# Masking attention probabilities on GpSimd instead of in TensorE's exponent sum, the result normalised on ScalarE, and the work lists made anew

## The chip, the cores and the metric

The kernel runs on one core of a Trainium2 chip. The metric is the device time of one execution in microseconds; lower is better. The core has TensorE (PE, matrix products), VectorE (DVE), ScalarE (ACT), GpSimd (POOL) and SyncE (SP, which only issues transfers here). Each takes its instructions in the order in which they are written, and waits on semaphores where it needs another's result. GpSimd can't reach PSUM, the memory into which TensorE writes.

## The reference, cut to what matters

The input is `x`, 128 sequences of 128 tokens of 128 features, with an adjacency matrix `adj` (128 x 128, about one entry in eight is not zero).

```python
# layer 0: two graph convolutions, then LSTMs over windows of 1 to 4 tokens
h = relu(adj @ (x @ Wg0 + bg0));  h = relu(adj @ (h @ Wg1 + bg1))
for p in 1, 2, 3, 4:
    last = lstm_last(Wih[p-1], Whh[p-1], ..., windows of p tokens of h)
    h[:, p-1::p] = last                    # the last token of each window
x = layernorm(x + h)
# layer 1: attention with 4 heads of 32, only along edges
q, k, v = split(x @ W)
scores = q @ k.T / sqrt(32) + where(adj == 0, -inf, 0)
x = layernorm(x + softmax(scores) @ v)
```

## The kernel before

The 128 sequences are worked in 8 groups of 16, a group in 4 quads of 4 sequences. A product in float32 precision is made of float16 products of high and low halves (three matmuls, or six where there are two inputs). For each group there is the graph convolution (piece `g`), the recurrence, and the attention. The recurrence has 22 units, A to V; a unit is one time step of one window length for part of the group, and one PSUM bank of 256, 336 or 512 columns per gate. U and V are the last units, and the group's attention needs them.

**The attention of a quad** goes: `o` the hidden state is turned on PE; `y` DVE adds it to `x`; `b` DVE takes the statistics and POOL the inverse root (L672 to L687), `x` POOL normalises (L714); `t` PE turns the result; `q`, `k`, `v` project it. ACT writes the high half of each (L969, L974) and DVE the low half (L1134, L1139). Query and key go through DRAM into stacks. Then for each sequence `s` (L860 to L863): a matmul of the identity with the mask (0 or -1e30) opens the bank, 4 matmuls (one a head) add the scores, and DVE takes the maximum of each row (L1145). `p` and `h` turn the maxima and place them in the stack, so that the second score product has the row maximum subtracted already. `e` (function `expo`, L884 to L887) makes that product, transposed: again the identity times `mask_t` over 512 columns, then 4 matmuls. ACT takes the exponential into `prob_t` (L981), whose upper 16 bits of each word are read as the bfloat16 half `prob_hi`; POOL, or DVE for half of the last group, subtracts to get `prob_lo` (L722, L1126). `m` (L904 to L906) sums values with the probabilities for two sequences, DVE divides (L1173, L1178), POOL adds to the residual (L729). `B` and `r` are the second normalisation: statistics on DVE (L1100), inverse root on POOL, the scaling on POOL (L714). In the last group `O`, `N` stand for `B`'s part on DVE and POOL, and ACT scales with a bias and a factor (L988).

**What sets the order.** Each engine has a written list, `ORDER[engine]`. An entry is group, piece and place: `6e12` is group 6, piece `e`, quad 1, sequence 2; `7cV3` is group 7, gate 3 of unit V; in PE's list the bank follows a slash. While the recurrence of one group runs, the attention of the group before is laid between its gates. A PSUM bank is written again only when it was emptied (`bank_free`), and `prob_t` has one place for each of four sequences.

Of the kernel before, what the change touches and what calls it, by code (L numbers as in the profile page):

```python
# [21 lines left out]
F32 = mybir.dt.float32  # L22
F16 = mybir.dt.float16
BF16 = mybir.dt.bfloat16
ALU = mybir.AluOpType
# [3 lines left out]
P = 128  # L29
# [24 lines left out]
HI_BY_ACT = (256, 336, 512)  # L54


def gates_of(u):
    return (I_, G_, O_) if UNITS[u][1] == 0 else (I_, G_, F_, O_)


def units_before(u):
# [13 lines left out]
        0cH2/3 2g20/6 0cH1/0 0cH3/7 2g21/4 0cM0/5 0cM2/3 2g22/2 0cM1/6 0cM3/0 1cB0/1 2g23/4 1cB2/3 1cB3/2 0cJ0/7
        2g13/6 3g00/5 0cJ2/3 0cJ3/4 0cO0/0 3g01/5 2g30/1 0cO2/3 0cO3/6 1cD0/7 1cD2/2 3g02/3 1cD3/5 2g31/0 1cE0/1
        1cE2/4 1cE3/3 0cL0/2 2g32/6 0cL2/0 0cL1/7 0cL3/4 1cF0/1 2g33/5 1cF2/6 1cF3/0 1cG0/7 3g10/3 1cG2/2 3g11/5
        1cG1/6 1cG3/1 0cN0/4 3g12/3 0cN2/2 0cN1/5 0cN3/0 1cI0/6 1cI2/7 1cI3/3 0cQ0/2 0cQ2/1 0cQ1/5 0cQ3/4 0cP0/7
        0cP2/6 0cP3/1 1cH0/0 1cH2/5 1cH1/2 1cH3/6 1cK0/7 1cK2/5 1cK1/3 1cK3/2 0cS0/0 0cS2/4 0cS1/5 0cS3/1 1cJ0/6
        1cJ2/3 1cJ3/7 0cR0/4 0cR2/5 0cR1/0 0cR3/2 1cM0/3 1cM2/6 1cM1/5 1cM3/1 0cU0/0 0cU2/7 0cU1/4 0cU3/6 1cL0/5  # L80
        1cL2/3 1cL1/7 1cL3/2 0cT0/4 0cT2/0 0cT1/3 0cT3/1 1cO0/7 0o0/5 1cO2/6 0o1/0 1cO3/5 2cA0/6 2cA2/3 2cA3/7
        3g03/4 1cN0/0 1cN2/2 1cN1/3 1cN3/1 0cV0/6 0cV2/2 0cV1/5 0cV3/3 1cQ0/7 1cQ2/0 3g20/2 0t0/4 1cQ1/5 3g21/0
        1cQ3/2 2cB0/1 3g22/4 2cB2/0 0k0/6 2cB3/5 0o3/7 0o2/4 1cP0/3 3g13/0 1cP2/6 0q0/7 1cP3/1 2cC0/4 0t1/6
        2cC2/3 2cC3/5 1cS0/2 3g30/0 1cS2/3 3g23/7 1cS1/1 3g31/0 1cS3/4 2cE0/6 0q1/3 2cE2/7 0v0/0 2cE3/5 1cR0/1
        0s00/2 1cR2/7 0s01/3 1cR1/6 0s02/0 1cR3/2 2cD0/7 3g32/3 2cD2/0 0t2/4 2cD3/5 2cG0/3 3g33/0 0q2/6 0v2/4
        2cG2/7 0k2/1 2cG1/0 0s03/5 2cG3/6 1cU0/2 0v1/7 0h0/4 1cU2/1 4g00/5 0k1/0 1cU1/3 0t3/4 1cU3/7 1cT0/1
        0s20/5 1cT2/6 0s21/3 1cT1/0 4g01/2 1cT3/4 2cF0/6 1o0/5 2cF2/0 1o1/7 2cF3/2 3cA0/1 0s10/3 3cA2/5 0s11/4
        3cA3/0 0s12/7 2cI0/6 0e00/3 2cI2/5 0s13/4 0e01/1 0q3/2 2cI3/3 1cV0/5 0k3/7 1cV2/1 0m00/6 1cV1/4 4g02/0
        0e02/1 1cV3/6 3cB0/7 4g03/0 0h1/1 3cB2/2 4g10/4 3cB3/3 2cK0/5 4g20/2 2cK2/0 4g11/1 1o2/7 2cK1/4 4g12/6
        2cK3/2 3cE0/0 0e10/3 1o3/1 0s30/7 0e11/4 3cE2/6 0e03/5 3cE3/1 0s22/3 4g21/4 2cM0/7 0s23/6 2cM2/5 1t0/2  # L90
        2cM1/3 0m01/4 2cM3/0 1v0/6 0e12/5 1q0/2 0m10/4 2cH0/3 1k0/1 2cH2/5 0h2/7 2cH1/4 0e13/6 2cH3/2 3cC0/1
# [24 lines left out]
        5cK1/2 3t3/6 5cK3/7 4cN0/3 2e21/5 6g31/0 4cN2/1 2e22/2 4cN1/4 2e23/6 4cN3/5 5cM0/0 3s00/7 5cM2/1 3s01/2
        5cM1/4 3s02/6 5cM3/3 4cP0/7 3s03/1 4cP2/5 3v0/2 4cP3/6 3t2/4 5cJ0/0 6g21/1 5cJ2/5 2s33/7 5cJ3/2 4cS0/1
        6g22/7 4cS2/6 2h3/5 4cS1/3 2m20/0 4cS3/6 4cR0/7 3k2/5 4cR2/4 2m21/0 4cR1/2 3q2/3 4cR3/4 5cL0/5 2e30/1
        5cL2/0 6g23/2 5cL1/3 2e31/1 5cL3/7 4cU0/0 7g00/6 4cU2/2 2m30/4 3h0/1 4cU1/3 2e32/5 4cU3/6 5cO0/2 6g32/4
        5cO2/7 3s10/5 5cO3/3 6g33/1 4cT0/0 3e00/4 4o0/7 3e01/2 4o1/5 4cT2/6 3s11/1 4cT1/4 3s12/7 4cT3/3 5cN0/2  # L120
        2e33/5 5cN2/6 3q3/1 5cN1/7 3k3/5 5cN3/4 4cV0/0 3s13/6 4cV2/1 2m31/3 4cV1/7 7g01/5 4cV3/2 5cP0/6 3h1/1
        5cP2/3 7g02/4 3m00/5 3e02/1 5cP3/3 5cQ0/7 3s20/4 5cQ2/6 3s21/1 3e10/5 3s22/0 3s30/4 5cQ1/6 3s31/1 5cQ3/5
        6cA0/3 4o3/0 6cA2/2 4o2/6 6cA3/4 6cC0/7 7g10/1 6cC2/2 3s23/6 6cC3/3 6cB0/5 3e11/2 6cB2/6 7g11/1 6cB3/2
        5cS0/4 7g03/7 5cS2/0 3h2/6 5cS1/1 3m10/5 5cS3/6 6cD0/0 7g12/5 6cD2/2 3e03/1 6cD3/3 6cE0/4 7g13/2 6cE2/5
        7g20/1 6cE3/7 5cU0/6 3e20/0 5cU2/2 3e21/5 5cU1/1 3m01/4 5cU3/3 5cR0/0 3e12/2 5cR2/5 3e13/4 5cR1/1 3v2/6
        5cR3/7 6cG0/5 5o0/2 6cG2/1 3s32/3 6cG1/0 3s33/6 6cG3/4 5cT0/1 7g21/3 5cT2/7 3m11/6 5cT1/0 3e22/5 5cT3/2
        6cF0/3 7g22/7 6cF2/4 3h3/5 5o1/0 6cF3/6 7cA0/1 7g23/7 7cA2/4 3m20/3 7cA3/2 5cV0/5 7g30/4 5cV2/7 3e30/3
        5cV1/6 3v3/1 5cV3/4 4t1/7 7cB0/3 7g31/6 3e23/5 7cB2/2 3e31/1 7g32/0 7cB3/6 6cI0/5 7g33/7 6cI2/1 4t0/0
        6cI3/2 3m21/4 6cH0/3 3e32/1 6cH2/7 5o2/4 6cH1/6 3e33/5 6cH3/1 7cE0/0 3m30/7 7cE2/2 3m31/5 7cE3/6 7cC0/3
# [214 lines left out]
def after(sem, *item):  # L344

    return COUNT[sem][item]

EITHER = {"x1": (("x1_done_pool", "x"), ("x1_done_dve", "x")), "out": (("out_done_pool", "r"), ("out_done_act", "r")),  # L350
          "prob_lo": (("prob_lo_pool", "e"), ("prob_lo_dve", "e")), "root1": (("rstd_done1", "b"), ("rstd_done1", "n"))}


# [860 lines left out]
```

## Time and profile before

| | us |
|---|---|
| median of 3 runs (877.6 to 878.75) | 877.78 |
| the profiled execution, its own time | 875.42 |
| its span from the first to the last instruction | 873.6 |
| PE busy | 831.4 |
| DVE busy | 707.7 |
| ACT busy | 646.7 |
| POOL busy | 425.1 |

The profile counts an engine as busy from an instruction's start to its end; matmuls overlap, so a matmul's duration is longer than the time that it holds PE, and that time is read from the distance between two starts. All durations in the next sections are from this one execution.

### The profile page before, as it was taken

The page shows a single profiled execution, that of the slowest core. Times are in us where ns is not written, and L with a number is a line of the kernel's source. Part 1 is how long each engine was busy: PE and PEld are TensorE (multiplying, and loading weights), DVE is VectorE, ACT ScalarE, POOL GpSimd, SP SyncE. Part 2 cuts the span into 40 slices and gives each one's busy share as a digit, 9 for nine tenths or more (in the row PEclk, how much of TensorE's full clock was granted, in tenths as well). Part 3 has the DMA queues.
Part 4 walks back from the last instruction along what each step waited for, and adds up shares of the span by engine and source line. Part 5 has one row for each costly group of instructions (what it writes and reads, how often), then busy time and mean ns, then how long its engine had stood idle before and what let it go on. Part 6 is the DMA issues. An engine that isn't in the chain of part 4 may idle for free.

```text
span 873.6 us, 21057 instructions
## 1 busy us (share of the span) xinstructions
PE 831.4 (95%) x7856; PEld 615.7 (70%) x7856; DVE 707.7 (81%) x1652; ACT 646.7 (74%) x1321; POOL 425.1 (49%) x954
## 2 busy tenths in 40 slices
PE   6999999999999999999999999999999999997773
PEld 6877777867766778777576788777656677875552
DVE  4767777889887878878888778877888888888984
ACT  4878888888778877888877877888878677763434
POOL 4000000513652426667441437647715767788876
PEclk9999999999999999999999999999999999998886
DMA  8110100233322131212333223101352341531631
GB/s 254 44 33 13 37 1 25 80 101 94 104 74 86 45 103 50 61 35 90 103 110 116 74 68 93 38 17 35 103 158 86 93 130 43 159 116 45 182 110 50
DMA packets 101220, 71.19 MB, mean 81 GB/s; under 512 B 9216, under 2 KB 100224, under 8 KB 101120
## 3 DMA queue, kind: packets, MB, share of 16 engines
q1 hardware_dynamic: 99392, 68.80, 26.5%
q8 instruction: 64, 1.05, 0.5%
q10 hardware_dynamic: 1728, 1.05, 0.4%
q14 instruction: 36, 0.29, 0.1%
HBM read 44.38 MB, written 25.17 MB: 80 GB/s over the span
## 4 chain that ended last, share of the span: by engine, by line
PE 87%; POOL 5%; DMA 2%; DVE 2%; SPq 1%; issue 1%; ACT 1%; ACTq 0%; POOLq 0%; DVEq 0%
PE ps L798 11%; PE ps L799 11%; PE ps L800 11%; PE ps L802 6%; PE ps L804 6%; PE ps L803 6%; PE ps L773 3%; PE ps L775 3%; PE ps L777 3%; PE ps L771 3%; PE ps L863 3%; PE ps L860 3%; PE ps L887 2%; PE ps L884 2%; PE ps L748 2%; PE ps L750 2%
## 5 line engine op out<-in xcount | busy, mean ns | idle before, releaser
L946 ACT ACTIVATE ps<-ps,bias_half 128x256 f32<-128x256 f32 (+2 forms) x448 | 237.0, 537 | 94.9 <-PE ps L804 78.6
L722 POOL TENSOR_TENSOR prob_lo<-prob_t 128x512 f16<-128x512 f32 x120 | 125.6, 1052 | 112.3 <-ACT prob_t L981 112.0
L798 PE MATMUL ps<-state_hi,w_hi 128*128 128x256 f16 (+2 forms) x528 | 162.1, 307 | 0.3 <-ACT gate_g L946 0.3
L800 PE MATMUL ps<-state_lo,w_hi 128*128 128x256 f16 (+2 forms) x528 | 161.5, 306 | 0.0
L799 PE MATMUL ps<-state_hi,w_lo 128*128 128x256 f16 (+2 forms) x528 | 161.4, 306 | 0.0
L672 POOL TENSOR_TENSOR mean_sum<-stats 128x4 f32<-128x4 f32 x56 | 11.6, 207 | 245.2 <-DVE stats L1100 245.2
L946 ACT ACTIVATE gate_g<-ps,bias 128x512 f32<-128x512 f32 (+2 forms) x176 | 100.7, 572 | 31.5 <-PE ps L804 20.1
L1066 DVE SCALAR_TENSOR_TENSOR ps<-ps,tanh_c 128x512 f32<-128x512 f32 (+2 forms) x176 | 95.5, 546 | 31.0 <-ACT tanh_c L956 30.1
L804 PE MATMUL ps<-run_lo,w_hi 128*128 128x256 f16 (+2 forms) x384 | 115.8, 301 | 0.0
L803 PE MATMUL ps<-run_hi,w_lo 128*128 128x256 f16 (+2 forms) x384 | 115.7, 301 | 0.0
L802 PE MATMUL ps<-run_hi,w_hi 128*128 128x256 f16 (+2 forms) x384 | 115.7, 301 | 0.0
L1145 DVE TENSOR_REDUCE row_max<-ps 128x4 f32<-128x512 f32 x128 | 87.0, 685 | 15.8 <-PE ps L863 14.9
L981 ACT ACTIVATE prob_t<-ps 128x512 f32<-128x512 f32 x128 | 75.1, 598 | 33.2 <-PE ps L887 32.7
L714 POOL TENSOR_SCALAR x<-x,minus_mean,rstd 128x128 f32<-128x128 f32 x224 | 98.2, 456 | 1.7
L729 POOL TENSOR_TENSOR x<-mixed,x 128x256 f32<-128x256 f32 x64 | 47.9, 751 | 64.3 <-DVE mixed L1178 64.2
L1048 DVE SCALAR_TENSOR_TENSOR ps<-ps,gate_g 128x256 f32<-128x256 f32 (+2 forms) x128 | 69.7, 546 | 9.9 <-ACT gate_g L946 8.9
L956 ACT ACTIVATE tanh_c<-cell 128x336 f32<-128x336 f32 (+2 forms) x144 | 69.1, 483 | 3.2 <-DVE cell L1060 1.7
L800 PEld LDWEIGHTS ps<-state_lo,w_hi 128*128 128x128 f16 x528 | 51.3, 97 | 24.2
L1031 DVE TENSOR_TENSOR u<-ps,bg 128x512 f32<-128x512 f32 x64 | 43.8, 687 | 24.7 <-PE ps L775 10.2
L798 PEld LDWEIGHTS ps<-state_hi,w_hi 128*128 128x128 f16 x528 | 51.6, 98 | 15.9 <-ACT gate_g L946 0.4
L799 PEld LDWEIGHTS ps<-state_hi,w_lo 128*128 128x128 f16 x528 | 51.8, 98 | 15.0
L687 POOL TENSOR_TENSOR rstd<-var_eps,minus_half 128x4 f32<-128x4 f32 x56 | 56.9, 1015 | 4.4
(115 smaller groups left out, 2221.3 us busy)
## 6 DMA issues: line engine op xcount, KB each, us to landing
x_res<-in_x SPq DMA_DIRECT2D x32, 256.0 KB, 3.0
key_stack<-kept_key_hi SPq DMA_DIRECT2D x64, 128.0 KB, 2.6
query_stack<-kept_query_hi SPq DMA_DIRECT2D x64, 128.0 KB, 2.6
out<-x SPq DMA_DIRECT2D x32, 256.0 KB, 2.4
x_in<-in_x_t SPq DMA_DIRECT2D x29, 256.0 KB, 3.0
kept_key_hi<-key_hi SPq DMA_DIRECT2D x32, 128.0 KB, 1.7
kept_key_lo<-key_lo SPq DMA_DIRECT2D x32, 128.0 KB, 2.1
key_stack<-kept_key_lo SPq DMA_DIRECT2D x32, 128.0 KB, 2.6
```

What stands on the lines that cost most here:

```text
L714: ins = pool.tensor_scalar(x1[:, g % 2, r, :], x1[:, g % 2, r, :], minus_mean[:, i, r:r + 1], rstd[:, i, r:r + 1], ALU.add, ALU.mult)
L722: pool.tensor_tensor(prob_lo[:, b, :, :], prob_t[:, b, :, :], prob_hi[:, b, :, :], ALU.subtract).then_inc(S["prob_lo_pool"], 1)
L798: pe.matmul(o, w_hi[:, 0, w, :], in_hi, start=True, stop=False)
L799: pe.matmul(o, w_lo[:, 0, w, :], in_hi, start=False, stop=False)
L800: mm = pe.matmul(o, w_hi[:, 0, w, :], in_lo, start=False, stop=t == 0)
L802: pe.matmul(o, w_hi[:, 1, w, :], own(run_hi, g, u), start=False, stop=False)
L803: pe.matmul(o, w_lo[:, 1, w, :], own(run_hi, g, u), start=False, stop=False)
L804: mm = pe.matmul(o, w_hi[:, 1, w, :], own(run_lo, g, u), start=False, stop=True)
L946: act.activation(dst, gate_bank(g, u, i), ACT.Tanh, bias=bc[:, w:w + 1], scale=scale).then_inc(S["gate_act"], 1)
L981: act.activation(prob_t[:, b, :, :], bank(g, "e", q, b).rearrange("p (h t) -> p h t", h=HEADS), ACT.Exp, scale=HD ** -0.5).then_inc(S["exp ...
L1066: dve.scalar_tensor_tensor(out=gate_bank(g, u, O_), in0=gate_bank(g, u, O_), scalar=1.0, in1=own(tanh_c, g, u), op0=ALU.add, op1=ALU.mult) ...
L1145: dve.tensor_reduce(row_max[:, q, b:QB * HEADS:QB], bank(g, "s", q, b).rearrange("p (h t) -> p h t", h=HEADS), AX_X, ALU.max).then_inc(S[" ...
```

## The change

In groups 0 to 6 piece `f` takes the place of `e` on POOL: it multiplies the bits of the exponentials, read as 32-bit integers, by 0 or 1 (`edge_t`, from the adjacency), and then subtracts as before. For these 112 sequences PE no longer opens the bank with the mask. Group 7 keeps the mask on PE. In groups 0 to 6 the second scaling (`r`) goes from POOL to ACT, for which POOL makes an offset (`C` in place of `B`). In group 7 the first scaling goes from DVE (L1119) to ACT (`y`). All five lists are made anew; SP's has the same transfers in another order. `GATE_ORDER` and `FORGET_BY_POOL` have values that leave the gates as they were; `cell_forget` on POOL and `GATE_ORDER` are not used by the lists.

```diff
+            def prob_kept(g, q, b):
+                pool.wait_ge(S["expo_done"], after("expo_done", g, "e", q, b))
+                if g == 0:
+                    pool.wait_ge(mask_done, 3)
+                bits = prob_t[:, b, :, :].bitcast(I32)
+                pool.tensor_tensor(bits, bits, edge_t[:, None, :].to_broadcast([P, HEADS, T]),
+                                   ALU.mult).then_inc(S["prob_kept"], 1)
+                pool.wait_ge(S["prob_kept"], after("prob_kept", g, "f", q, b))
+                pool.tensor_tensor(prob_lo[:, b, :, :], prob_t[:, b, :, :], prob_hi[:, b, :, :],
+                                   ALU.subtract).then_inc(S["prob_lo_pool"], 1)
...
-                pe.matmul(o, identb[:], mask_t[:, None, :].to_broadcast([P, HEADS, T]),
-                          start=True, stop=False, skip_group_check=True)
+                masked_here = (g, "f", q, b) not in COUNT.get("prob_kept", {})
+                if masked_here:
+                    pe.matmul(o, identb[:], mask_t[:, None, :].to_broadcast([P, HEADS, T]),
+                              start=True, stop=False, skip_group_check=True)
...
-            def normalise_result(g, q):
-                act.wait_ge(S["offset_done2"], after("offset_done2", g, "N", q))
-                for b in range(QB):
-                    r = q * QB + b
-                    ins = act.activation(x1[:, g % 2, r, :], x1[:, g % 2, r, :], ACT.Identity, bias=offset[:, r:r + 1],
-                                         scale=rstd[:, 1, r:r + 1])
-                ins.then_inc(S["out_done_act"], 1)
+            def normalise(n):
+                def go(g, q):
+                    i = int(n) - 1
+                    sem_name, count = done_by("offset2", g, q) if n == "2" else ("offset_done1", after("offset_done1", g, "n", q))
+                    act.wait_ge(S[sem_name], count)
+                    for b in range(QB):
+                        r = q * QB + b
+                        ins = act.activation(x1[:, g % 2, r, :], x1[:, g % 2, r, :], ACT.Identity,
+                                             bias=offset[:, i, r:r + 1], scale=rstd[:, i, r:r + 1])
+                    ins.then_inc(S["out_done_act" if n == "2" else "x1_done_act"], 1)
...
+                    if piece == "C":
+                        pool.wait_ge(S["rstd_done2"], after("rstd_done2", g, piece, q))
+                        pool.tensor_tensor(offset[:, i, cut], minus_mean[:, i, cut], rstd[:, i, cut],
+                                           ALU.mult).then_inc(S["offset_done2"], 1)
```

Of the lists, the ends that the prediction counts. PE, from the last gate on (bank numbers after the slash):

```diff
-        7cV3/0 6m00/5 6e02/1 6e10/6 6e03/4 6e11/1 7o1/6 6v3/4 6s30/3 6s31/1 6s32/7 6s33/5 6h2/4 6m10/2 6m01/6
-        7o2/3 6e12/1 7o3/4 6e13/7 6e20/0 6h3/2 6e21/5 6m11/3 7t0/1 6e22/7 6e23/2 7v0/0 7k0/5 7q0/6 7t2/4 6m20/7
-        6e30/1 6e31/2 7k2/3 7q2/5 6m21/6 6e32/1 7t1/4 6e33/2 7v2/3 6m30/1 7q1/2 7k1/4 7v1/7 7s00/3 7t3/0 7s01/2
...
+        7cT2/6 6s30/2 7cT1/1 6h2/0 6e12/6 6s31/3 7cT3/2 6s32/6 6e13/3 6s33/0 7o0/7 7o1/6 6m10/0 6e20/3 6e21/1
+        6m11/7 6e22/4 6e23/3 7cV0/1 6h3/6 7cV2/4 7cV1/5 7cV3/3 7t0/2 6m20/0 6e30/6 6e31/4 7q0/5 7k0/1 7t1/2
+        7v0/7 7k1/5 7q1/2 7o2/1 7o3/6 6m21/3 7v1/0 6e32/7 6e33/4 6m30/1 7s00/6 7s01/7 7s02/4 7s03/2 7t2/5 7t3/6
...
```

DVE, around the last low half of unit V (`7jV`):

```diff
-        6s20 7aV 7y0 6s21 7fV 5m31 7b0 5B3 7o0 7dV 6s22 6m00 6v3 6s23 7y1 6s30 7uV 6s31 6p2 7b1 6h2 6s32 7jV
-        6m10 6s33 7y2 6p3 7b2 6h3 7o1 7x0 6m01 7o2 7y3 7t0 7b3 7x2 6m11 7k0 7q0 7t2 6B1 7o3 7x1 7k2 7x3 7t1 6m20
...
+        6m10 6h3 7aV 7fV 7dV 7t0 6m11 6B0 7q0 7uV 7t1 7k0 7jV 6m20 7v0 7y2 7y3 7b2 7b3 7o2 7o3 7q1 7k1 7s00 6m30
+        7v1 7s01 7s02 7s03 7p0 7t2 7h0 7s10 7t3 7s11 7q2 6B1 6m21 7s12 7k2 7s13 7q3 7v3 7p1 6m31 7k3 6B2 7v2 7h1
+        6B3 7s20 7e01 7s21 7s22 7m00 7e03 7s23 7s30 7p2 7m01 7h2 7s31 7e11 7s32 7s33 7B0 7e13 7O0 7p3 7m11 7h3
...
```

After `7cV3` PE's list has 92 entries before and 70 after the change; after `7jV` DVE's has 89 and 73, ACT's, after the high half `7iV`, 46 and 42.

## Rows read from the trace of the kernel before

**Rows 1.** The page: span, and busy time of each engine with its share.

```profile
span 873.6 us, 21057 instructions
PE 831.4 (95%) x7856; PEld 615.7 (70%) x7856; DVE 707.7 (81%) x1652; ACT 646.7 (74%) x1321; POOL 425.1 (49%) x954
```

**Rows 2.** Windows: stretch, length, busy time (instructions) of each engine, granted clock, DMA.

```profile
0.00:50.00 50.00, 43.18 (x304) 36.33 (x305) 29.78 (x50) 29.81 (x50) 8.84 (x14) 1.00 0.47 134
50.00:750.00 700.00, 698.43 (x6378) 512.49 (x6377) 581.17 (x1317) 560.24 (x1157) 317.46 (x743) 1.00 0.25 73
...
700.00:750.00 50.00, 50.00 (x584) 39.70 (x583) 43.88 (x116) 39.23 (x88) 38.03 (x84) 1.00 0.35 103
...
750.00:785.70 35.70, 33.76 (x423) 26.66 (x421) 30.12 (x83) 22.61 (x49) 28.83 (x66) 1.00 0.42 127
796.50:866.70 70.20, 49.57 (x661) 35.28 (x657) 57.16 (x172) 26.98 (x50) 58.69 (x109) 0.82 0.34 100
866.70:873.60 6.90, 0.00 (x0) 0.00 (x0) 0.00 (x0) 3.29 (x8) 1.78 (x6) 0.50 0.27 76
```

**Rows 3.** Timelines: the last gate matmul of PE, and the last low half of DVE.

```profile
785.40 0.27 PE L804 MATMUL ps<-run_lo,w_hi 128*128 128x256 f16 x1
796.07 0.40 DVE L1080 TENSOR_TENSOR state_lo<-ps,state_hi 128x256 f16<-128x256 f32 x1
```

**Rows 4.** Timeline of PE: start, duration, line, tiles, count, in one expo.

```profile
211.99 0.38 PE L884 MATMUL ps<-mask_t,identb 128*128 128x512 bf16 x1
212.21 0.39 PE L887 MATMUL ps<-query_stack,key_stack 98*128 98x128 f16 x4
```

**Rows 5.** Windows of line L884 alone: PE's mask of the exponent.

```profile
50.00:750.00 700.00, 33.74 (x89) 8.69 (x89) 1.00 0.25 73
750.00:873.60 123.60, 16.44 (x39) 4.09 (x39) 0.87 0.36 106
```

**Rows 6.** Groups of DVE: count, busy, mean ns, idle before.

```profile
L1145 DVE TENSOR_REDUCE row_max<-ps 128x4 f32<-128x512 f32 x128 | 87.0, 685 | 15.8 <-PE ps L863 14.9
L1119 DVE TENSOR_SCALAR x<-x,minus_mean,rstd 128x128 f32<-128x128 f32 x16 | 7.8, 548 | 0.1
L1100 DVE BATCH_NORM_STATS2 stats<-x 128x6 f32<-128x128 f32 x256 | 55.3, 278 | 2.9 <-POOL x L729 2.7
L1178 DVE TENSOR_TENSOR mixed<-ps,recip 128x256 f32<-128x256 f32 x64 | 27.2, 425 | 6.9 <-DVE recip L1173 0.5
```

**Rows 7.** Single lines of POOL: durations ns min/median/max, first and last start.

```profile
L722 POOL TENSOR_TENSOR prob_lo<-prob_t x120: 1033/1042/1487, 214.6 to 860.4; 128x512 f16<-128x512 f32 x120
L729 POOL TENSOR_TENSOR x<-mixed,x x64: 722/728/1229, 221.5 to 864.5; 128x256 f32<-128x256 f32 x64
L672 POOL TENSOR_TENSOR mean_sum<-stats x56: 203/207/217, 151.0 to 836.3; 128x4 f32<-128x4 f32 x56
L714 POOL TENSOR_SCALAR x<-x,minus_mean,rstd x224: 447/453/878, 156.6 to 841.8; 128x128 f32<-128x128 f32 x112
L704 POOL TENSOR_TENSOR offset<-minus_mean,rstd x4: 200/201/201, 854.6 to 868.6; 128x4 f32<-128x4 f32 x4
```

**Rows 8.** Waits of PE for POOL: in all, times, longest (us).

```profile
PE ps L904 <- POOL prob_lo L722: 1.7, 2, 1.0
```

**Rows 9.** Single lines of DVE that read SBUF: durations ns min/median/max.

```profile
L1119 DVE TENSOR_SCALAR x<-x,minus_mean,rstd x16: 313/339/1116, 801.9 to 816.7; 128x128 f32<-128x128 f32 x16
L1126 DVE TENSOR_TENSOR prob_lo<-prob_t x8: 659/840/1268, 840.3 to 861.8; 128x512 f16<-128x512 f32 x8
L1153 DVE TENSOR_SCALAR shift_parts<-row_max x32: 152/166/879, 195.6 to 849.0; 128x16 f16<-128x16 f32 x32
```

**Rows 10.** Timeline of ACT near the end: eight of the scalings in a row.

```profile
867.04 3.43 ACT L988 ACTIVATE x<-x,offset,rstd 128x128 f32<-128x128 f32 x8 [4.59 <-POOL offset L704]
```

**Rows 11.** Windows, POOL alone: busy time before the first prob_lo, and from it on.

```profile
0.00:214.60 214.60, 29.75 (x79) 1.00 0.23 69
214.60:870.00 655.40, 395.32 (x876) 0.98 0.29 85
```

More of the change, by code:

```diff
@@ L54 @@
 HI_BY_ACT = (256, 336, 512)
+GATE_ORDER = (I_, G_, F_, O_)
+FORGET_BY_POOL = False
 def gates_of(u):
-    return (I_, G_, O_) if UNITS[u][1] == 0 else (I_, G_, F_, O_)
+    return tuple(i for i in GATE_ORDER if i != F_ or UNITS[u][1] > 0)
 def units_before(u):
@@ L75 @@
[L75 to L79, printed above, removed]
@@ L155 @@
+        7h1/0 7s20/5 7s21/2 7s22/7 7s23/6 7m00/3 7e10/1 7e11/4 7s30/0 7s31/5 7m01/2 7s32/7 7e12/3 7h2/1 7s33/6
+        7e13/4 7m10/0 7e20/2 7e21/1 7m11/5 7e22/3 7e23/4 7h3/7 7m20/6 7e30/2 7m21/1 7e31/3 7e32/5 7e33/7 7m30/4
+        7m31/0
     """,
@@ L332 @@
              "B": [n + "2" for n in ("pair_done", "half_done", "square_done", "eps_done", "rstd_done")],
-             "n": ["eps_done1", "rstd_done1"], "N": ["eps_done2", "rstd_done2", "offset_done2"],
-             "x": ["x1_done_pool"], "r": ["out_done_pool"], "e": ["prob_lo_pool"], "m": ["z_done"]},
+             "C": [n + "2" for n in ("pair_done", "half_done", "square_done", "eps_done", "rstd_done", "offset_done")],
+             "n": ["eps_done1", "rstd_done1", "offset_done1"], "N": ["eps_done2", "rstd_done2", "offset_done2"],
+             "x": ["x1_done_pool"], "r": ["out_done_pool"], "e": ["prob_lo_pool"], "f": ["prob_kept", "prob_lo_pool"],
+             "g": ["product_done", "forget_pool"], "m": ["z_done"]},
 }
@@ L346, in after @@
     return COUNT[sem][item]
-EITHER = {"x1": (("x1_done_pool", "x"), ("x1_done_dve", "x")), "out": (("out_done_pool", "r"), ("out_done_act", "r")),
-          "prob_lo": (("prob_lo_pool", "e"), ("prob_lo_dve", "e")), "root1": (("rstd_done1", "b"), ("rstd_done1", "n"))}
+EITHER = {"x1": (("x1_done_pool", "x"), ("x1_done_dve", "x"), ("x1_done_act", "y")), "out": (("out_done_pool", "r"), ("out_done_act", "r")),
+          "prob_lo": (("prob_lo_pool", "e"), ("prob_lo_pool", "f"), ("prob_lo_dve", "e")),
+          "forget": (("forget_done", "f"), ("forget_pool", "g")), "offset2": (("offset_done2", "C"), ("offset_done2", "N")),
+          "root2": (("rstd_done2", "B"), ("rstd_done2", "C")), "root1": (("rstd_done1", "b"), ("rstd_done1", "n"))}
 def done_by(what, g, *at):
@@ L387, in bank_emptied @@
         elif i == F_:
-            sem, last = "forget_done", (g, "f", u)
+            sem, last = ("gate_act", last) if FORGET_BY_POOL else ("forget_done", (g, "f", u))
         elif i == O_:
@@ L462, in build @@
         rstd = sb("rstd", [P, 2, GB], F32)
-        offset = sb("offset", [P, GB], F32)
+        offset = sb("offset", [P, 2, GB], F32)
         moments = sb("moments", [P, 2, GB, 2], F32)
@@ L664, in _, with inverse_root @@
             pool.wait_ge(consts_done, CONSTS + 1)
-            def inverse_root(n):
+            def inverse_root(n, n_piece):
                 def go(g, q):
-                    i, piece = int(n) - 1, "bB"[int(n) - 1]
+                    i, piece = int(n) - 1, n_piece
                     cut = slice(q * QB, (q + 1) * QB)
                     even, odd = (stats[:, i, cut, 3 * h:3 * h + 3] for h in range(2))
-                    pool.wait_ge(S["stats_done" + n], after("stats_done" + n, g, piece, q))
+                    pool.wait_ge(S["stats_done" + n], after("stats_done" + n, g, "bB"[i], q))
                     pool.tensor_tensor(mean_sum[:], even[:, :, 1], odd[:, :, 1], ALU.add)
@@ L701, in go @@
                                        ALU.pow).then_inc(S["rstd_done" + n], 1)
-                    if n == "2":
-                        pool.wait_ge(S["rstd_done2"], after("rstd_done2", g, piece, q))
-                        pool.tensor_tensor(offset[:, cut], minus_mean[:, i, cut], rstd[:, i, cut],
-                                           ALU.mult).then_inc(S["offset_done2"], 1)
+                    pool.wait_ge(S["rstd_done" + n], after("rstd_done" + n, g, piece, q))
+                    pool.tensor_tensor(offset[:, i, cut], minus_mean[:, i, cut], rstd[:, i, cut],
+                                       ALU.mult).then_inc(S["offset_done" + n], 1)
                 return go
@@ L710, in go @@
                     i = int(n) - 1
-                    pool.wait_ge(S["rstd_done" + n], after("rstd_done" + n, g, "bB"[i], q))
+                    sem_name, count = done_by("root" + n, g, q)
+                    pool.wait_ge(S[sem_name], count)
                     for b in range(QB):
@@ L723, in prob_low, with cell_forget @@
                                    ALU.subtract).then_inc(S["prob_lo_pool"], 1)
+            def prob_kept(g, q, b):
[8 more added lines that the diff above has]
+                                   ALU.subtract).then_inc(S["prob_lo_pool"], 1)
+            def cell_forget(g, u):
+                f, c = own(forget, g, u), own(cell, g, u)
+                pool.wait_ge(S["gate_act"], after("gate_act", g, "c", u, F_))
+                pool.tensor_tensor(f, f, c, ALU.mult).then_inc(S["product_done"], 1)
+                pool.wait_ge(S["product_done"], after("product_done", g, "g", u))
+                pool.tensor_tensor(f, f, c, ALU.add).then_inc(S["forget_pool"], 1)
             def residual(g, q, m):
@@ L730, in residual @@
                                    ALU.add).then_inc(S["z_done"], 1)
-            run("POOL", {"b": inverse_root("1"), "B": inverse_root("2"), "n": root_of_moments("1"),
+            run("POOL", {"b": inverse_root("1", "b"), "B": inverse_root("2", "B"), "C": inverse_root("2", "C"),
+                         "f": prob_kept, "g": cell_forget, "n": root_of_moments("1"),
                          "N": root_of_moments("2"), "x": normalise("1"), "r": normalise("2"), "e": prob_low,
@@ L883, in expo @@
                 t = slice(b * T, (b + 1) * T)
-                pe.matmul(o, identb[:], mask_t[:, None, :].to_broadcast([P, HEADS, T]),
-                          start=True, stop=False, skip_group_check=True)
+                masked_here = (g, "f", q, b) not in COUNT.get("prob_kept", {})
+                if masked_here:
+                    pe.matmul(o, identb[:], mask_t[:, None, :].to_broadcast([P, HEADS, T]),
+                              start=True, stop=False, skip_group_check=True)
                 for h in range(HEADS):
-                    mm = pe.matmul(o[:, h, :], key_stack[0:STACK, q, h, t],
-                                   query_stack[0:STACK, q, h, t],
-                                   start=False, stop=h == HEADS - 1, skip_group_check=True)
+                    mm = pe.matmul(o[:, h, :], key_stack[0:STACK, q, h, t], query_stack[0:STACK, q, h, t],
+                                   start=not masked_here, stop=h == HEADS - 1 or not masked_here, skip_group_check=True)
                 mm.then_inc(S["expo_mm"], 1)
@@ L944, in gate_act @@
                 bc, scale = (bias, 1.0) if i == G_ else (bias_half, 0.5)
-                dst = own(gate_g, g, u) if i == G_ else gate_bank(g, u, i)
+                dst = (own(gate_g, g, u) if i == G_ else own(forget, g, u) if i == F_ and FORGET_BY_POOL
+                       else gate_bank(g, u, i))
                 act.activation(dst, gate_bank(g, u, i), ACT.Tanh, bias=bc[:, w:w + 1],
@@ L1057, in cell_sum @@
             def cell_sum(g, u):
-                dve.wait_ge(S["forget_done"], after("forget_done", g, "f", u))
+                sem_name, count = done_by("forget", g, u)
+                dve.wait_ge(S[sem_name], count)
+                if FORGET_BY_POOL:
+                    dve.wait_ge(S["input_done"], after("input_done", g, "a", u))
                 dve.scalar_tensor_tensor(out=own(cell, g, u), in0=own(forget, g, u), scalar=0.5,
```

442 lines of the change are left out of this document (224 added, 218 removed).

## The prediction

> **What bounds the kernel now.** I read the busy times first, then windows by stretch, then distances between starts. PE is busy for 831.4 of 873.6 us, DVE for 707.7, ACT for 646.7, POOL for 425.1 [rows 1]. The windows split that [rows 2]: from 50 to 750 us PE has 698.4 us of 700 at granted clock 1.00, while DVE has 581.2 (83%), ACT 560.2 (80%) and POOL 317.5 (45%). So for 700 us PE is the bound and only what shortens PE's own list counts. Behind 785.7 us, where the last gate of the recurrence ends [rows 3], no gates are left to fill PE. From 796.5 to 866.7 PE has 49.6 of 70.2 us at clock 0.82, DVE 57.2 and POOL 58.7: there two engines off PE and the chain through them set the pace. In the last 6.9 us only the scaling and the store run. The reader should see two regimes: PE's sum until the last gate, and then about 88 us of draining.
>
> **The mask leaves PE: the main term.** A mask matmul's duration is 0.38 us, but the next matmul starts 0.22 us behind it (211.99 to 212.21) [rows 4]; 512 columns at 2.4 GHz, the level of clock 1.00, are 0.213, and I take 0.215. The lists have 16 sequences in each of 7 groups: 112 x 0.215 = 24.1 us. 89 masks start in the stretch where PE is full [rows 5], 19.1 us which nothing hides. The other 23 of groups before the last (39 less 16) start behind 750 us, where PE has 33.8 of 35.7 us up to the last gate and slack after; their 4.9 us count only if the new lists pack PE ahead of the last gate. They do.
>
> **What the lists put ahead of the last gate.** PE's list behind it falls from 92 entries to 70. Gone from there, all of groups 6 and 7: 10 `e` and 4 `s` (0.43 each, five matmul slots), 4 `m` (24 of 0.025, 0.6), a `v` (0.645), an `o` (0.43), 2 `h` (0.16): 9.8 us. That goes ahead of the gate; the same entries without their mask are 10 x 0.215 less, which is inside the 24.1. The 4 `e` that stay lose 0.9 us behind the gate. So the last gate moves from 785.7 by -24.1 + 9.8 + 0.9 = -13.4, to 772.3 us, with the idle time of PE before it unchanged at 10.3 us (785.7 less 43.2, 698.4 and 33.8) [rows 2].
>
> **From the last gate to the last hidden state.** It takes 796.5 - 785.7 = 10.8 us [rows 3], though the recurrence needs only six short operations there. DVE's list has 22 entries from `7aV` to `7jV`, some 13.6 us of work, and afterwards 11, some 6.6 us. By proportion 10.8 would be 5.2; the six operations that must follow each other, at about 0.4 us, bound it from below by 2.6, the old order by 10.8 from above. I take 7: the state is there at 779.3.
>
> **The draining.** Behind `7jV` DVE's list has 89 entries, then 73. Gone are: 3 of piece `m` (0.63 each: 1.9), one `s` (0.69), one `p` (0.49), an `h` (0.2), one aggregation (0.6), four `x` (4 x 4 x 0.548 = 8.8), two `t`, one `k` and one `q` (0.69 each: 2.7), one `B` (1.1), 16.5 us by the means [rows 6]. Summed over all 89 entries these means give 67.9 where the window shows 57.2 busy, since neighbours overlap, a factor of 0.84 [rows 2]. So 13.9 less: 43.3 us of DVE. To it come DVE's idle time, 70.2 - 57.2 = 13.0 before, and the 6.9 us behind its last instruction. With less work as filling, waits on the transfers and on POOL show more often: between 13 and 20, and I take 15. Sum: 779.3 + 43.3 + 15 + 6.9 = 844.5.
>
> **POOL's multiply.** No row has an integer multiply. Nearest are the subtraction of the same size, 1.04 us, and the float addition of 256 elements, 0.728, against 0.207 for 4 elements: (0.728 - 0.207) / 252 = 2.07 ns an element, so 1.26 us for 512 [rows 7]. The lower end is 1.04; an integer path could be twice as dear, 2.5. I take 1.26, as the addition writes 32-bit words in place as this does. POOL gets 112 x 1.26 = 141.1 and 28 offsets of 0.2 (5.6), and loses 112 scalings of 0.453 (50.7): 425.1 becomes 521, 61% of 848. The latency from the exponential to `prob_lo` grows from 1.04 to 2.3 us; what hides it is that `m` stands several entries behind its `e`, between gates. PE waited for `prob_lo` only 1.7 us in all [rows 8]; if that cover goes, each of 56 pairs could wait up to two multiplies, 2.5 us. The cover is thin for `6m11`, which stands seven entries behind `6e13` in the new list.
>
> DVE instructions that read only SBUF vary with what POOL does: the small shift parts take 0.166 in the median and up to 0.879, DVE's `x` 0.339 and up to 1.116, `prob_lo` on DVE 0.659 to 1.268 [rows 9]. With POOL busier by 12 points, 32 + 32 + 8 such instructions waiting 0.7 us in one more case of eight lose 6 us at most in work off the bound, and I count nothing; the sixteen `x` that leave DVE are the ones that suffered most, and are in the sum. The Trainium skill (SBUF — State Buffer, Who interferes with whom) says that DVE operations in a two-port mode or with two SBUF inputs and GpSimd's lock each other out of a shared port pair for a whole instruction; that speaks against more work on POOL, and the spread of these durations agrees. The same notes (GPSIMD Engine Reference, Elementwise — side-by-side cycle accounting) give about 2.6 cycles at 1.2 GHz an element for two inputs; by that page an estimate for the multiply is 1.11 us and a fixed part, and the sum would stay as it is.
>
> **ACT.** Eight scalings in a row take 3.43 us, 0.43 each [rows 10], so a quad takes 1.7. 28 quads of `r` and 4 of `y` add 55 us: ACT goes from 646.7 to about 702. Of that about 35 are in the draining, and 29.8 in the first 50 us, so until the last state ACT has 637 of 729 us, 87% where it had 80; DVE has (700 - 43 - 30) / 729 = 86% where it had 83. An `r` waits for POOL's offset, and behind it on ACT are the gates' tanh, which free PE's banks. In the new list `r` stands far behind `C`, so this wait is covered; if not, each is a stall of some 3 us (the inverse root's chain). For PE's stalls from engines nearly full I take 2 us, bounds 0 and 20.
>
> **Sum.** Span 844.5 + 2 = 846.5. The profiled execution lies 1.8 us above its span (875.42 against 873.6), which gives 848.3; the median of the runs is 2.4 above that execution, so 850.7, in round 851 us. That is 27 us or 3.1% less than 877.78.
>
> **Rivals.**
> First, **ACT and DVE crowd PE**: with PE full, DVE at 86 and ACT at 87% the lists can't hold PE at 99.8% any more. For it: two engines near 87% at once, with instructions of 0.4 to 1.7 us in a fixed order, leave little room when one is late; against it: from 700 to 750 us PE was busy throughout with DVE at 88% (43.9 of 50) [rows 2]. With 2 to 3% of 722 us idle, 14 to 22 us, minus the 2 counted: 863 to 871 us.
> Second, **slower, POOL becomes the bound**: place, POOL's queue from the first probabilities at 214.6 us. Before it POOL has 29.8 us of work [rows 11]; behind it 425.1 - 50.7 + 5.6 - 29.8 = 350.2 without the multiplies, and up to 870 us there is room for 655.4. It decides from a multiply of (655.4 - 350.2) / 112 = 2.7 us on. At 3 us the end would be at 214.6 + 350.2 + 336 + 3.6 = 904 and the time some 908. For it: no trace shows this operation; against it: every elementwise row of POOL is at 1.6 to 2.1 ns an element above its fixed part, and this would be over 5.
> Third, **the lists give back what the mask gave**: another order of transfers and pieces fails in places, the draining keeps 77 us behind the last state and DVE's lag 10.8 at each late unit. The mask's 19.1 us in the full stretch against 10 to 20 lost: 868 to 878.
> Fourth, **more is won**: the lag is 3, the draining idles 13 and nothing stalls: 851 - 8 = 843 or less.
>
> **How the numbers follow.** Forecast (845 to 860): 0.58. Crowding: 0.19. POOL the bound, or another slowdown of this kind: 0.07. Given back: 0.07, of it 0.02 within the 0.2% (1.8 us) that a measurement can't tell from no change. More won: 0.09. The range leaves out the slower cases, a third of the crowding and part of the best: 841 to 866. Faster by over 0.2%: 0.91; the same: 0.02; slower: 0.07.
>
> **What would show it.** No L884 but 16; PE still over 99% busy from 50 to 750; the last gate near 772 and the last low half near 779; 65 us from there to the end; multiplies of 1.1 to 1.4 us; the wait of L904 for POOL under 5 us. Wrong it would be with multiplies over 2 us, with PE idle more than 5 us before 750, released by ACT or DVE, or with a draining of over 75 us.

## The result, and the profile after

The changed kernel takes 865.88 us (median of 4 runs, 864.82 to 867.89) against 878.26 for the kernel before on the same chip: ratio 0.9863, 95% interval 0.9848 to 0.9878. So it is faster by 1.4%, or 12.4 us; forecast were 851 us and 27. The profiled execution took 864.82 us, its span is 862.9.

The page after: span and busy times, to be read against [rows 1], and its slices for POOL and the granted clock (each digit is a fortieth of the span, in tenths).

```profile
span 862.9 us, 20994 instructions
PE 813.0 (94%) x7744; PEld 603.7 (70%) x7744; DVE 696.8 (81%) x1637; ACT 689.0 (80%) x1449; POOL 522.7 (61%) x986
...
POOL 4000002144766459786179568876789779999986
PEclk9999999999999999999999999999999999998986
```

POOL's and DVE's sums came as forecast (521 and 700). ACT has 689.0 where 702 was forecast, and PE 18.4 less than before, where the masks alone were counted as 24.1. The average of 61% hides what the slices show: POOL is nearly full near the end. Up to 750 us PE is busy for 690.2 of 700 us, 98.6% where over 99% was forecast; of the waits in that stretch POOL ended 3.5 us, DVE and ACT together 5.3. Windows of the kernel after (columns as in [rows 2]), cut at the last gate and at the last low half of the state:

```profile
0.00:50.00 50.00, 43.88 (x294) 36.61 (x295) 29.67 (x51) 32.04 (x55) 8.83 (x14) 1.00 0.47 134
50.00:795.40 745.40, 728.72 (x6883) 537.62 (x6883) 618.09 (x1440) 618.49 (x1312) 458.76 (x872) 0.99 0.26 76
795.40:801.40 6.00, 4.89 (x63) 3.38 (x62) 5.24 (x15) 5.54 (x14) 5.76 (x8) 1.00 0.14 44
801.40:862.90 61.50, 35.51 (x511) 26.13 (x509) 43.76 (x134) 32.94 (x71) 49.33 (x94) 0.80 0.41 117
```

The last gate ends at 795.4 us. It was to be at 772.3, and before it was at 785.7 [rows 3]: though PE has lost 24 us of masks, it comes later than before. What follows is as forecast: 6.0 us to the last state (7 forecast, 10.8 before), 61.5 us of draining with 43.8 of DVE (65.2 and 43.3 forecast, 77.1 before).

The chain that ended last, in its part from 700 us (start, duration, what):

```profile
710.78 1.31 POOL prob_t L744
712.16 1.04 POOL prob_lo L747
...
736.58 1.23 POOL prob_t L744
737.88 1.04 POOL prob_lo L747
738.92 1.24 POOL prob_t L744
740.23 1.04 POOL prob_lo L747
742.98 1.03 POOL rstd L696
744.28 1.25 POOL prob_t L744
...
805.28 1.23 POOL prob_t L744
806.58 1.05 POOL prob_lo L747
807.63 0.25 issue
808.73 0.49 PE ps L894
```

For 97 us, from 710.8 to 807.6, every step but short gaps is POOL's: multiply (L744), subtraction (L747), inverse roots, first scaling (L727) and residual (L762). POOL is busy for 91.6 of these 96.8 us. The multiply itself is not dear. Its line (ns min/median/max) and what PE waited for between 50 and 800 us (in all, times, longest):

```profile
L744 POOL TENSOR_TENSOR prob_t<-prob_t,edge_t x112: 1262/1274/1300, 192.4 to 814.2; 128x512 int32<-128x512 int32 x112
```

```profile
PE ps L939 <- POOL prob_lo L747: 5.8, 4, 2.3
PE ps L858 <- POOL x L727: 2.3, 2, 1.9
PE ps L832 <- DVE run_lo L1124: 1.9, 4, 1.0
```

1.274 us were 1.26 in the forecast. PE's waits for POOL between 50 and 800 us were 1.9 us before (1.0 for `prob_lo`, 0.9 for `x`) and are now 8.1.

Part of this is the clock. From 750 us to the gate the granted clock averages 0.89, where the kernel before had 1.00 [rows 2]: it is at the lower level for 3.4 us from 760.1, behind a wait of 1.9 us for POOL's `x`, and for 6.8 us from 787.4, at the end of the wait of 2.3 us for `prob_lo`. By 0.11 of 45.4 us this costs PE up to 5 us (an estimate). The same kernel run again (experiment 8) has one such fall of 6.8 us, behind a wait of 3.2 us for `prob_lo`, and its gate comes at 797.9: two executions of one kernel differ by 2.5 us in the gate.

### The profile page after: what moved, and what is told of

It reads as the page before. It is cut to its first block, busy times and chain, and to the rows that moved or that the text cites. A ratio compares the mean times of both kernels' runs of the same rounds, so it can differ in the third digit from the quotient of the medians.

```text
span 862.9 us, 20994 instructions
## 1 busy us (share of the span) xinstructions
PE 813.0 (94%) x7744; PEld 603.7 (70%) x7744; DVE 696.8 (81%) x1637; ACT 689.0 (80%) x1449; POOL 522.7 (61%) x986
## 4 chain that ended last, share of the span: by engine, by line
PE 74%; POOL 17%; DVE 4%; DMA 2%; issue 1%; ACT 1%; SPq 1%; ACTq 0%; POOLq 0%; DVEq 0%
PE ps L832 10%; PE ps L834 9%; PE ps L833 9%; PE ps L838 5%; PE ps L837 5%; PE ps L836 5%; POOL prob_t L744 5%; POOL prob_lo L747 4%; PE ps L807 4%; PE ps L811 3%; PE ps L809 3%; PE ps L805 3%; PE ps L897 2%; PE ps L894 2%; PE ps L923 2%; POOL x L762 2%
## 5 line engine op out<-in xcount | busy, mean ns | idle before, releaser
L744 POOL TENSOR_TENSOR prob_t<-prob_t,edge_t 128x512 int32<-128x512 int32 x112 | 142.8, 1275 | 97.2 <-ACT prob_t L1017 97.1
L747 POOL TENSOR_TENSOR prob_lo<-prob_t 128x512 f16<-128x512 f32 x112 | 116.6, 1041 | 8.8
L982 ACT ACTIVATE gate_g<-ps,bias 128x512 f32<-128x512 f32 (+2 forms) x176 | 100.4, 571 | 23.1 <-PE ps L838 13.5
L1189 DVE TENSOR_REDUCE row_max<-ps 128x4 f32<-128x512 f32 x128 | 87.1, 686 | 19.8 <-PE ps L897 19.5
L1027 ACT ACTIVATE x<-x,offset,rstd 128x128 f32<-128x128 f32 x144 | 59.3, 487 | 16.2 <-POOL offset L716 11.3
L992 ACT ACTIVATE tanh_c<-cell 128x256 f32<-128x256 f32 (+2 forms) x144 | 69.2, 482 | 1.0 <-DVE cell L1104 0.4
L939 PE MATMUL ps<-value_hi,prob_t 128*128 128x33 f16 x512 | 45.6, 179 | 15.2 <-POOL prob_lo L747 9.0
```

The costliest lines, as they stand in the source:

```text
L744: pool.tensor_tensor(bits, bits, edge_t[:, None, :].to_broadcast([P, HEADS, T]), ALU.mult).then_inc(S["prob_kept"], 1)
L747: pool.tensor_tensor(prob_lo[:, b, :, :], prob_t[:, b, :, :], prob_hi[:, b, :, :], ALU.subtract).then_inc(S["prob_lo_pool"], 1)
L982: act.activation(dst, gate_bank(g, u, i), ACT.Tanh, bias=bc[:, w:w + 1], scale=scale).then_inc(S["gate_act"], 1)
L1189: dve.tensor_reduce(row_max[:, q, b:QB * HEADS:QB], bank(g, "s", q, b).rearrange("p (h t) -> p h t", h=HEADS), AX_X, ALU.max).then_inc(S[" ...
```

## The experiments

All ratios are against the kernel before on the same chip, whose medians were 878.9 to 879.7 us. "Gate" is the end of the last gate in the profiled execution. In the lists `f` is multiply and subtract on POOL, `e` the subtraction alone with the mask on PE.

**1. The multiply left out.** In `prob_kept`, with the mask of groups 0 to 6 still gone from PE:

```diff
-                pool.tensor_tensor(bits, bits, edge_t[:, None, :].to_broadcast([P, HEADS, T]),
-                                   ALU.mult).then_inc(S["prob_kept"], 1)
-                pool.wait_ge(S["prob_kept"], after("prob_kept", g, "f", q, b))
```

> The changed kernel with the multiplies left out and the mask still gone from PE (probabilities without an edge stay in): POOL's work falls by 112 x 1.35 us (1.28 and the wait behind it). Theory POOL (its queue is the bound from about 710 to 807 us): the last gate comes back to 772 to 778 us and the time to 840 to 848 us. Rival crowding (PE waits because ACT and DVE are near 87%): these keep their work, so 860 to 866 us.

856.99 us, ratio 0.9748 (0.9723 to 0.9773). The multiply costs some 9 to 10 us, which has the sign that the backlog on POOL asks for, but half the size. The gate is at 787.8, not at 772 to 778.

```profile
50.00:787.80 737.80, 727.97 (x6896) 538.06 (x6895) 620.29 (x1442) 618.84 (x1315) 327.53 (x771) 1.00 0.26 77
```

POOL is at 44% in this stretch, and PE has 9.8 us idle all the same. Something besides POOL holds the gate. The longest of PE's named waits from 50 us to the gate (in all, times, longest) are:

```profile
PE ps L828 <- DVE run_lo L1120: 4.1, 5, 2.4
PE ps L890 <- DMA key_stack<-kept_key_hi: 1.3, 1, 1.3
PE ps L854 <- DVE state_lo L1120: 1.2, 1, 1.2
```

`run_lo` and `state_lo` are the low halves of the hidden state that DVE writes for the next gates. The kernel before had no such wait for `run_lo` up to its gate.

**2. All masks back on PE**, under the new lists: what the lists and the moved scalings do alone.

```diff
+for _g in "0123456":
+    ORDER["POOL"] = ORDER["POOL"].replace(f" {_g}f", f" {_g}e")
```

> The new lists with all masks on PE and no multiply: the lists and the moved scalings alone. Against the kernel without multiply and without masks (857 us) it has 112 masks of 0.215 us more on PE. If PE was the bound wherever a mask was taken out, it is 24 us slower, 879 to 883 us, no faster than the kernel before. If a part of the masks only filled PE's waiting, 19 us or fewer: 870 to 876 us.

875.39 us, ratio 0.9958 (0.9937 to 0.9979). The lists give 0.4%, the mask's removal under them 18.4 us of the 24.1, and the multiply takes 9 back. The time is within the second of the two expectations. The windows show what kind of 0.4% it is:

```profile
50.00:806.70 756.70, 748.73 (x6997) 547.80 (x6996) 619.83 (x1440) 622.27 (x1314) 327.49 (x770) 1.00 0.26 75
806.70:812.70 6.00, 5.25 (x64) 3.63 (x63) 5.08 (x15) 5.49 (x13) 1.35 (x3) 1.00 0.17 58
812.70:873.30 60.60, 36.96 (x513) 27.04 (x511) 43.10 (x135) 33.08 (x71) 43.13 (x89) 0.78 0.41 118
```

The gate moved from 785.7 to 806.7, and what lies behind it shrank from 87.9 to 66.6 us: the two nearly cancel. Not all of the 21 us ahead of the gate is work. The distances between PE's starts, less the usual (median) distance for each kind of matmul, give what PE lost up to the gate: 15.4 us before and 25.8 here. So the entries moved ahead are some 10 us of work, as the prediction counted, and 10.4 us are new waiting, 6.4 of it behind 700 us. (PE's idle time by the windows rises only from 10.3 to 15.0, because a matmul that stands alone is drawn with its full duration, 0.38 us in [rows 4] where the next starts 0.22 behind.) The largest named wait is again for DVE's `run_lo`, 3.6 us in 5 times.

**3. The mask alone, under the old lists**: the kernel before with the mask of groups 0 to 6 left out and nothing in its place.

```diff
+                masked_here = g == NG - 1
```

> The kernel before, lists and all, with PE's mask of the exponent left out in groups 0 to 6 and nothing put in its place (probabilities without an edge stay in). PE loses 24.1 us of work, 19.1 of it where it was full. If PE was the bound there as the windows say: 855 to 861 us, 19 to 24 less than before. If 5 us of it only uncover other waits, as with the new lists (875 to 857): 860 to 863 us.

866.99 us, ratio 0.9865 (0.9829 to 0.9901). A miss of both expectations: PE's 24.1 us are worth 12.7 (8.7 to 15.0 by the interval) under the lists that were made with them.

```profile
50.00:772.40 722.40, 714.44 (x6709) 529.91 (x6709) 609.95 (x1402) 577.64 (x1206) 345.85 (x808) 1.00 0.26 77
...
785.20:863.20 78.00, 49.16 (x621) 35.32 (x621) 56.79 (x172) 29.85 (x58) 59.33 (x113) 0.74 0.33 96
```

The gate comes 13.3 us earlier. Of the 112 masks 14 stood behind the gate (3.0 us), where DVE has the same 57 us of work as in [rows 2] and the draining stays at 78. The other 98 are 21.1 us, and 7.8 of them turned into waits. From 50 to 750 us PE's waits in this order are all under 1 us and for many releasers: behind PE's full list other waits stood close.

**4. The multiply, under the old lists**: pieces `e` of POOL's old list made `f` for groups 0 to 6.

> The lists of the kernel before, with the multiply on POOL and without PE's mask for groups 0 to 6, nothing else moved. PE loses 24 us, POOL gets 150 us and keeps the 51 us of scaling, 573 us in all. Theory POOL: POOL, 76 to 82% busy from 700 to 796 us before, gets another 40 to 50 us there: the time is 880 to 900 us, slower than before. Rival crowding: ACT has less than in the changed kernel, so it would be faster than it: 852 to 862 us.

956.22 us, ratio 1.0873 (1.0835 to 1.0911). Slower by 77 us where I expected up to 20. PE's waits from 50 to 800 us:

```profile
PE ps L940 <- POOL prob_lo L748: 45.1, 20, 4.7
PE ps L859 <- POOL x L728: 1.8, 1, 1.8
```

POOL is only 59% busy (566.6 of 953.9), but `m` stands in PE's list where `prob_lo` used to be ready, and all of PE waits behind it. From 200 to 700 us, with POOL at 59 to 65%, PE is idle for 36 us: this is the price of POOL's latency. From 700 us to the gate at 844.9 POOL is 91% busy (132.2 of 144.9 us), and there its sum counts too. Part of the loss is the clock. In these waits the granted clock falls to the lower level nine times before the gate, first at 247.1 us behind a wait of 3.0 us. Its mean is 0.948 where the same matmuls under the same lists had 0.973 in experiment 3, and PE's busy time is 836.4 us instead of 815.7. The new lists' worth is mostly that they put the multiply where it fits.

**5. Where the multiplies cost.** The multiply and the mask left out of groups 5 and 6 alone, and of groups 0 to 4 alone.

```diff
+for _g in "56":            # and "01234"
+    ORDER["POOL"] = ORDER["POOL"].replace(f" {_g}f", f" {_g}e")
...
+                masked_here = (g, "f", q, b) not in COUNT.get("prob_kept", {}) and g not in (5,6,)
```

> The changed kernel without the multiply in groups 5 and 6 alone (their masks are gone too; probabilities without an edge stay in there). The multiplies cost 9 us in all (866 against 857). If the late backlog on POOL holds them all: 857 to 859 us. If each group's multiplies cost alike, two sevenths: 863 us.

> The counterpart: no multiply in groups 0 to 4, and no mask there; groups 5 and 6 multiply. Late backlog: 864 to 866 us, next to nothing gained. Costs alike: 859 to 860 us.

860.65 us (0.9790, 0.9772 to 0.9807) and 863.32 us (0.9821, 0.9800 to 0.9842). Taken from the changed kernel's 0.9863 these are 0.73 and 0.42% of 879.7, 6.4 and 3.7 us, together the 10.1 of experiment 1. A late group's multiplies cost 3.2 us, an early one's 0.7: neither expectation alone, but the late backlog holds two thirds. Both gains are clear of the changed kernel's interval; each is uncertain by about 2 us.

**6. Masks of the late groups back on PE**, the edit of experiment 2 for some groups.

> The changed kernel with the mask of group 6 alone back on PE (POOL's f becomes e for its 16 sequences, same lists). PE gets 3.4 us, POOL loses 16 x 1.35 = 22 us in the stretch that is full on POOL. Theory POOL: 848 to 858 us, faster than the changed kernel by 8 to 18. Rival crowding: PE's 3.4 us more, so 866 to 870 us.

864.51 us (0.9823, 0.9785 to 0.9861): between the two expectations, and its interval overlaps the changed kernel's; POOL lost 20 us of work and the gate did not move (796.5). Its chain still runs over POOL from 711.8 to 761 with group 5's multiplies, and then:

```profile
773.06 0.61 ACT value_hi L1012
773.67 4.75 DMA kept_key_hi<-key_hi
778.43 0.30 SPq L633
778.77 2.51 DMA key_stack<-kept_key_hi
781.33 0.39 PE ps L896
```

> The changed kernel with the mask of group 5 alone back on PE. POOL's full stretch from 711 to 761 us is group 5's; group 6's multiplies stand where PE has slack anyway. Late backlog: group 5 is the half that costs, so 860 to 863 us, as good as with both groups. Rival (the backlog only moves on to group 6's multiplies): 864 to 867 us.

865.78 us (0.9854, 0.9834 to 0.9874): in the rival's range. The chain agrees: it runs over POOL from 754 to 807 us, now with group 6's multiplies.

> The changed kernel with the mask of groups 5 and 6 back on PE, same lists. The one before it (group 6 alone) still had POOL full from 711 to 761 us with group 5's multiplies, and behind that waited for the key's transfers. Theory POOL backlog: without them the chain leaves POOL, PE gets 6.9 us of masks and 8 to 12 us of waiting go: 858 to 862 us. Rival (POOL isn't what costs, the last stretch is the transfers' and DVE's): only the masks show, 868 to 872 us.

863.37 us (0.9819, 0.9788 to 0.9850): a gain of 0.44%, smaller than expected, and the two intervals just touch. Experiment 8 repeats it.

> The same with groups 4, 5 and 6. Each group's masks cost PE 3.4 us where it is full. Theory POOL backlog: group 4's multiplies run beside a PE that is full, so giving them up costs 2 to 4 us against groups 5 and 6 alone: 861 to 866 us. Rival (each multiply delays a product on PE wherever it stands): no worse or better than 5 and 6 alone, 855 to 860 us.

863.75 us (0.9828, 0.9797 to 0.9858), within the first expectation's range; but the 2 to 4 us that giving up group 4 was to cost don't show; it can't be told from groups 5 and 6 alone.

**7. Other engines.** Three of four scalings left out on ACT in groups 0 to 6:

> The changed kernel with three of four scalings of the result left out on ACT in groups 0 to 6 (84 instructions of 0.43 us, 36 us of ACT; their part of the output isn't scaled). Theory POOL: 863 to 866 us, within 3 us of the changed kernel, since ACT isn't the bound. Rival crowding: ACT falls from 87 to 82% before the last gate, and 8 to 14 us come back: 852 to 858 us.

869.93 us (0.9891, 0.9867 to 0.9916). 29 us of ACT less and nothing gained, so ACT isn't the bound. It lies above both expectations, with an interval that overlaps the changed kernel's. Its gate is at 797.2, between the changed kernel's two (795.4 and 797.9), and its draining is 3.5 us longer at a granted clock of 0.73 against 0.80; why is open.

DVE's row maxima over half the columns, with the multiply left out as in experiment 1 (the maxima are those of half the entries):

> The kernel without the multiply, and DVE's row maxima over the first half of the columns (0.35 us in place of 0.685, 128 times: 43 us of DVE gone; the maxima are those of half the rows' entries). Crowding by DVE (90% busy from 600 to 700 us without the multiply): 8 to 15 us come back, 842 to 849 us. Rival (what is left are the order and the transfers): 854 to 858 us, as without the edit, and faster only behind the last state.

855.63 us (0.9744, 0.9708 to 0.9780): DVE's busy time fell from 697.6 to 667.4 us, and the time by 1.4, inside the interval. The gate comes at 784.5, 3.3 us earlier, little more than the 2.5 between two executions of one kernel, and PE still waits 3.0 us for `run_lo`. So it isn't DVE's load, or little of it. Where `run_lo` stands in DVE's order was not tried.

The stores of groups 0 to 6 cut to an eighth, with the multiply left out:

> The kernel without the multiply, and the stores of groups 0 to 6 cut to 16 of 128 partitions (that part of the output isn't written). The chain of the one without the multiply waits 4.95 us for a key's transfer at 765 us beside a store. If contention among transfers holds the last gate back: 850 to 854 us. If not: 856 to 858 us.

857.32 us (0.9748, 0.9730 to 0.9767): equal. The long transfer seen in experiment 6 isn't caused by the stores: with the multiply left out it takes 4.95 us at 765.0 us, and with the stores cut as well 5.04 at 764.4.

**8. A version that beats both.** On one chip: the changed kernel again, the masks of groups 5 and 6 on PE again, and only half of them (sequences 1 and 3 of each quad):

```diff
+for _g in "56":
+    for _b in "13":
+        for _q in "0123":
+            ORDER["POOL"] = ORDER["POOL"].replace(f" {_g}f{_q}{_b}", f" {_g}e{_q}{_b}")
```

> The changed kernel itself on the same chip, 865 to 868 us, as the measure for the other three.

> The mask of groups 5 and 6 on PE once more, with more rounds, beside the changed kernel: 0.3 to 0.5% faster than it (862 to 864 us against 866).

> In groups 5 and 6 only the sequences 1 and 3 of each quad have their mask on PE, 0 and 2 are multiplied on POOL: PE gets 16 masks (3.4 us), POOL loses 22 us spread over the whole full stretch. If POOL's backlog costs in proportion (6.4 us for the two groups): 862 to 864 us, as good as both groups on PE. If any multiply left behind sets PE's wait: 865 us.

866.73 us (0.9862, 0.9836 to 0.9889), 861.60 (0.9805, 0.9775 to 0.9835) and 860.97 (0.9789, 0.9758 to 0.9819). Both are 0.6 to 0.7% below the changed kernel, with intervals clear of its own, that of all the masks only just. Half the masks does as well as all.

## Why the prediction was wrong

The sign was right, and so was the reading that PE's own list is the bound before the change and the mask leaves it; the gain was less than half. The failing part is the forecast of the last gate, 772.3 against 795.4 us. The time is off by less (865.9 for 851), by luck rather than by insight: lag and draining came out 4.7 us shorter than forecast, and 2 us of stalls had been added for another reason. The 23.1 us come apart by the gates of four kernels, each gate good to 2 or 3 us:

| step, as the prediction put it | forecast | measured | off by |
|---|---|---|---|
| lists carry 9.8 us of work ahead of the gate, PE's idle time unchanged (785.7 to experiment 2) | 795.5 | 806.7 | 11.2 |
| 108 of the masks leave PE ahead of it, 23.2 us (experiment 2 to 1) | -23.2 | -18.9 | 4.3 |
| the multiply, covered (experiment 1 to the changed kernel) | 0 | 7.6 | 7.6 |

**"With the idle time of PE before it unchanged at 10.3"** failed most. PE's list was counted as a sum; as a sum the 9.8 us are right, and what was missing is 10 us of waiting (experiment 2). A piece moved ahead of the gate (a group-6 product, a projection) needs its inputs earlier too; where they aren't there, PE waits in its fixed order. These 11 us are there without any multiply, so they are not POOL's backlog; relieving ACT (with the multiply in place) and DVE gave nothing clear of noise. What in the new order causes them is open. PE's waits for DVE's `run_lo`, 3.6 us in experiment 2 and none before, point at the place of the recurrence in DVE's list for about a third. The transfers of query and key are another candidate; of the transfers I only tried the stores.

**"19.1 us which nothing hides"** failed too. Being 99.8% busy shows that PE is the bound, but not by how much: experiment 3 gave 12.7 of 24.1 us. The next wait lay close behind, and a windows view can't show how close. Under the new lists the mask's removal was worth 18.4.

**The multiply at nothing.** Its price was right (1.26 and 1.27 us), POOL's sum too (521 and 522.7). The step that failed was the cover: I divided by the whole span, though [rows 2] had POOL at 38.0 of 50 us from 700 to 750 and at 28.8 of 35.7 behind. From 700 to 810 us POOL had 87.1 us of work, so 22.9 were free. In the changed kernel 26 multiplies run there, 35.1 us at 1.35 with the wait behind each, and the scalings on POOL shrink from 17.5 us to 7.0. That makes 111.7 us of work for 110: no slack left, where the multiplies had been put at nothing. Such a sum, which needs only the lists and rows of before, shows that the stretch is full; it doesn't give the price, which experiment 1 puts at 9 to 10 us and experiment 5 at 6.4 for the two late groups. PE's named waits for POOL by 800 us are 8.1 us with the multiply and 0.3 without; up to 3 of the gate's 7.6 us are the clock that falls at such waits (an estimate from windows from 750 us to the gate: up to 5.0 us lost at 0.89 in the changed kernel, up to 1.9 at 0.95 in experiment 1). The rival "POOL becomes the bound from 2.7 us a multiply" took the same average over 655 us and put its threshold too high.

**Lag and draining** held: 6.0 us for 7, 61.5 for 65.2. Here the sum went over DVE, the busiest engine of that stretch, with its idle time taken from the same stretch. **ACT's and DVE's crowding**, the first rival, gave a time of 863 to 871 and so came nearest. PE's waits for the two up to 750 us (5.3 us) just pass the 5 that the prediction had named as a sign. But relieving ACT or DVE gave nothing clear of noise, so full engines aren't the reason; that it came nearest is mostly luck. The worry about instructions of DVE locked out by POOL cost nothing to be seen: DVE's sum is 696.8 for 700. By the Trainium skill (SBUF — State Buffer, Who interferes with whom) a DVE instruction with two inputs from SBUF contends with a GpSimd instruction that reads SBUF. The second shift part is such an instruction: its longest rose from 0.969 to 1.199 us, its median stayed at 0.176. One long instance neither contradicts this nor shows it:

```profile
L1200 DVE SCALAR_TENSOR_TENSOR shift_parts<-row_max,shift_parts x32: 174/176/1199, 184.1 to 841.4; 128x16 f16<-128x16 f32 x32
```

## What to carry to other kernels

When work moves to an engine with room, make the sum in the stretches where that engine is busiest, not over the span: 61% on average was a stretch of 97 us with POOL busy for 92. In a kernel with written orders, an engine at 99.8% tells where to cut and not what a cut brings: here it brought half of it under the old order and three quarters under the new. Price work carried across a late dependency as waits until a run says otherwise. Where an operation can be done on either of two engines, choose by stretch: here the mask back on PE where POOL was full was 0.6% faster than POOL throughout.

## What the runs showed that I had not expected

A latency of 1.3 us more per sequence on POOL made the old order 77 us slower than before, with POOL at 59% of the whole, while the same work in an order made for it was 12 us faster. An integer multiply of 128x512 in place on POOL with a broadcast second operand took 1.274 us, the rate of the float addition in [rows 7]. Draining times of the kernels with the new lists lay between 60.3 and 65.0 us and went with the granted clock of that stretch: 60.3 to 62.7 at 0.78 to 0.81, 60.7 to 64.0 at 0.75 to 0.77, 64.6 and 65.0 at 0.73. So single profiles don't tell differences of that size.
